# Edge stage of a graph network: a subtraction moved from GpSimd to VectorE, two additions and two loads moved in their order

**Profile.** One profiled execution on the slowest core, in us unless ns is written; L12 is line 12 of the kernel. 1 busy time (PEld: TensorE's weight loads), 2 busy tenths in 40 slices (PEclk: granted clock), 3 DMA queues, 4 the chain that ended last, 5 costly groups with the idle time before them and its releaser, 6 DMA issues. The chain is left out here.

```text
span 2390.4 us, 57771 instructions
## 1 busy us (share of the span) xinstructions
PE 2100.4 (88%) x13709; PEld 1664.7 (70%) x13710; DVE 1857.6 (78%) x5305; ACT 1384.5 (58%) x2593; POOL 1444.9 (60%) x1488
## 2 busy tenths in 40 slices
PE   3785799999999999999999999676199999999998
PEld 1674566666666666666666666575199999999998
DVE  7576799999999999999999999576256656656654
ACT  0344676777767777767777776266244444444443
POOL 0454777777777777777777777256624435434422
PEclk6898899999999999999999999887599999999999
DMA  4554777777777778777887777553333233233222
GB/s 132 106 163 113 212 227 227 228 231 228 227 230 226 233 224 234 222 230 229 229 230 223 234 226 214 175 179 130 138 54 74 43 80 73 39 81 78 38 43 44
DMA packets 282769, 391.30 MB, mean 164 GB/s; under 512 B 74486, under 2 KB 212230, under 8 KB 282592
## 3 DMA queue, kind: packets, MB, share of 16 engines
q0 software_dynamic: 93216, 267.31, 39.9%
q1 hardware_dynamic: 182448, 117.02, 17.8%
q10 hardware_dynamic: 7056, 6.43, 1.0%
HBM read 333.89 MB, written 57.74 MB: 164 GB/s over the span
## 5 line engine op out<-in xcount | busy, mean ns | idle before, releaser
L1046 POOL DMA_INDIRECT kv_in<-kv_table,src_i x864 | 820.5, 950 | 273.3 <-issue 205.8
L1208 DVE TENSOR_TENSOR kv_in<-kv_in,dkv 128x1024 f32<-128x1024 f32 x432 | 525.8, 1217 | 23.0 <-ACT dkv L1087 20.1
L1087 ACT ACTIVATE dkv<-dkv 128x1024 f32<-128x1024 f32 x432 | 435.2, 1007 | 82.6 <-PE dkv L1125 67.1
L1165 PE MATMUL agg_ps<-kv_in,onehot 128*128 128x256 f32 x1728 | 450.1, 383 | 1.1 <-DVE onehot L1226 1.1
L1875 POOL DMA_INDIRECT out_x<-weighed,row_i x106 | 164.5, 1552 | 404.0 <-DVEq L2057 373.8
L1983 ACT ACTIVATE h_ps<-h_ps,b_cols 128x256 f32<-128x256 f32 x424 | 171.3, 446 | 302.6 <-PE h_ps L1935 302.5
L1236 DVE CUSTOM_DVE_ANT_0 kv_in<-kv_in,q_ps 128x256 f32<-128x256 f32 x864 | 326.3, 414 | 24.9 <-PE q_ps L1150 21.5
L1165 PEld LDWEIGHTS agg_ps<-kv_in,onehot 128*128 128x128 f32 x1728 | 295.0, 189 | 34.9 <-issue 1.9
L1226 DVE TENSOR_SCALAR onehot<-iota_free,meta_in,factor 128x128 f32<-128x128 f32 x864 | 270.3, 371 | 16.5
L1149 PEld LDWEIGHTS q_ps<-q_hi,onehot_t 128*128 128x128 f32 x864 | 162.1, 188 | 161.4 <-issue 161.4
L1149 PE MATMUL q_ps<-q_hi,onehot_t 128*128 x864 | 268.7, 333 | 3.1 <-issue 2.9
(11 more groups left out here) (315 smaller groups left out, 4601.8 us busy)
## 6 DMA issues: line engine op xcount, KB each, us to landing
rel_in<-rel_rows SPq DMA_DIRECT2D x216, 128.0 KB
ea_in<-in_edge_attr_t SPq DMA_DIRECT2D x864, 32.0 KB
xs<-slot_x SPq DMA_DIRECT2D x55, 272.0 KB
kv_in<-kv_table,src_i POOLq DMA_INDIRECT x864, 3.5
kv_table<-kv_out SPq DMA_DIRECT2D x49, 256.0 KB
w_raw<-in_w POOLq DMA_DIRECT2D x12, 1024.0 KB
agg<-in_x SPq DMA_DIRECT2D x7, 896.0 KB, 10.8
res_table<-agg ACTq DMA_DIRECT2D x49, 128.0 KB
```

The source lines that it names most:

```text
L1046: pool.indirect_dma_start(kv_in[:, u, :], None, kv_table, bass.IndirectOffsetOnAxis(ap=src_i[:, h, u:u + 1], axis=0)) \
L1087: act.activation(dkv[:, p % 3, :, :], dkv[:, p % 3, :, :], ACT.Silu).then_inc(dkv_silu[p % 3], 1)
L1165: mm = pe.matmul(agg_ps[:, ds(slot, D)], onehot[:, p % 3, k, :], kv_in[:, 2 * p + k, D:2 * D], start=False, stop=(p == PAIRS - 1 and k == 1))
L1208: dve.tensor_tensor(kv, kv, dkv[:, p % 3, :, :], ALU.mult).then_inc(kv_made[p % 3], 1)
```

**Timings so far.**

| | before |
|---|---|
| median of 3 runs | 2394.5 us |
| profiled execution, its own time | 2392.14 us |
| span of the trace | 2390.4 us |
| granted TensorE clock, 600 to 1200 us | 1.00 |
| 600 to 1200 us: VectorE busy | 575.35 us |
| 600 to 1200 us: ScalarE busy | 425.61 us |
| 600 to 1200 us: GpSimd busy | 472.66 us |
| GpSimd low parts, `ea_lo`, 128x256, one | 748 ns |
| VectorE `kv_in` times `dkv`, 128x1024, one | 1217 ns |

**Reference program.**

```python
dk = silu(edge_attr @ Wdk.T + bdk)             # 100000 x 256, from 64 attributes
dv = silu(edge_attr @ Wdv.T + bdv)
attn = sum(q[dst] * k[src] * dk, axis=1)
attn = silu(attn) * cosine_cutoff(edge_weight)
msg = v[src] * dv * attn[:, None]
agg = segment_sum(msg, dst, num_segments=N)
```

**Modification.** GpSimd's subtraction `ea_lo = ea_in - ea_hi` is issued on VectorE, after the logits of every second pair, three pairs ahead of its use. The two additions to `agg` go from the third pair (after its product and factor) to the end of the second pair (after its logits). SyncE loads the block offsets and the meta columns of a half step ahead of its last two pairs of loads and not behind them. The VectorE loop is unrolled in another phase, with the same operations.

```diff
@@ SyncE
                     for p in range(PAIRS):
+                        if p == PAIRS - 2:
+                            if not isinstance(half, int):
+                                sp.wait_ge(added, 2 * half - 2)
+                            with nc.allow_non_contiguous_dma(reason="twelve numbers"):
+                                sp.dma_start(blocks_in[:, h, :], item_tab[1, ds(half * U, U)].unsqueeze(0)) \
+                                    .then_inc(blocks_landed[h], 16)
+                            sp.dma_start(meta_in[:, h, :, :].rearrange("p k u -> p (k u)"),
+                                         meta_cols[ds(half, 1), :, U:3 * U].rearrange("a p m -> (a p) m")) \
+                                .then_inc(meta_landed[h], 16)
...
-                    (the same lines behind the loop over p)
@@ GpSimd
-                def rest_of_edges(half, g):
-                    group_done(pool, ea_rounded, half, g)
-                    pool.sem_inc(gate_pool, 1)
-                    two = slice(2 * g, 2 * g + 2)
-                    pool.tensor_tensor(ea_lo[:, two, :], ea_in[:, two, :], ea_hi[:, two, :].bitcast(F32),
-                                       ALU.subtract).then_inc(ea_split[g], 1)
...
-                        if p % 2 == 0:
-                            rest_of_edges(half, p // 2)
@@ VectorE
+                def rest_of_edges(half, g):
+                    group_done(dve, ea_rounded, half, g)
+                    two = slice(2 * g, 2 * g + 2)
+                    dve.tensor_tensor(ea_lo[:, two, :], ea_in[:, two, :], ea_hi[:, two, :].bitcast(F32),
+                                      ALU.subtract).then_inc(ea_split[g], 1)
...
-                def half_step(h, half):
-                    for p in range(PAIRS):
+                AHEAD = 3
+
+                def steps(h, half, pairs, following):
+                    for p in pairs:
                         products(h, half, p)
                         factors(before(h, half, p, 1))
-                        add(before(h, half, p, SUM_LAG))
                         one_hots(before(h, half, p, 1))
                         logits(h, half, p)
+                        add(before(h, half, p, SUM_LAG - 1))
+                        if p % 2:
+                            if p + AHEAD < PAIRS:
+                                rest_of_edges(half, (p + AHEAD) // 2)
+                            elif following:
+                                rest_of_edges(half + 1, (p + AHEAD - PAIRS) // 2)
```

**Effect.** The edit saved 1.0% of the run time.

The changed kernel takes 2370.3 us (median of 4 runs, 2365.93 to 2373.2) against 2393.36 us for the kernel before (4 runs): a ratio of 0.9895, 95% interval 0.9874 to 0.9917. It is 23 us faster; 19 us had been forecast.

The account below looks back on a forecast made before the run. It took VectorE to bound the edge stage once TensorE's wait vanished: a step of 17.3 us falls to about 17.05, and 72 x 0.27 = 19 us saved gives 2375 us, range 2352 to 2400.

Parts of the forecast that it names:

- TensorE's wait of 0.73 us a step vanishes: Edge stage, before the matmul that clears the sums: TensorE's wait for two VectorE additions, 0.73 us a step, should vanish.
- VectorE sets the step afterwards: Edge stage: TensorE's own work is no limit below about 16.6 us a step, which leaves VectorE as the limit.
- The subtraction costs VectorE 1.0 to 1.2 us a step: Edge stage, VectorE: three subtractions of 128x256 a step, 0.33 to 0.4 us each, add 1.0 to 1.2 us.
- GpSimd's contention gives 0.73 us a step back: Edge stage, VectorE: factors no longer held by GpSimd's subtraction return 0.12 us a pair, 0.73 us a step.
- Busy time 16.9 to 17.1 us, idle 0.1 to 0.3 us, step 17.05 us: VectorE per six pairs in the edge stage: these busy and idle times, the step about 17.05 us, 0.27 us shorter.
- a little: Edge stage, VectorE's one-hots: some time also comes back without GpSimd's subtraction; no size given.
- The loads in the middle gain nothing: Earlier block and meta loads: claimed to gain nothing by themselves, since they end no wait in the edge stage.

**Why the prediction was right.**

The main cause is the place of the two additions to `agg`. They stood behind the third pair's product and factor, and TensorE waited 0.73 us a step of 17.31 us for them before it could clear the sums. Moved to the end of the second pair, with the subtraction still on GpSimd, they made the kernel 29 us faster (2365.3 against 2394.3 us), more than the 23 us of the whole change, and the wait went to zero. That run also had the loads in their new place, which are worth nothing measurable, and the VectorE loop in its new unrolling, which no run tested by itself.

In the old order the step is TensorE's work and its wait for the additions, in each of three runs: 16.56 and 0.73 us in the kernel before (step 17.31), 16.55 and 0.57 us with the subtraction moved and the additions late (17.11), 16.57 and 0.43 us with the subtraction left out of the kernel before (17.00). In the new order it is VectorE's work and 0.3 us: 16.70 and 0.28 us in the changed kernel (16.98), 16.58 and 0.29 us with the subtraction on GpSimd (16.87).

The points of the prediction, one by one:

- **TensorE's wait of 0.73 us a step vanishes.** Right. The idle time before the clearing matmul went from 25.6 us in 600 to 0.0. With the additions put back and the subtraction left on VectorE it was 0.57 us a step again and the kernel took 2378.8 us.
- **VectorE sets the step afterwards.** Right in the main, with a limit. It is busy 590.02 of 600 us, and all but 0.3 us of the rest is the short gap before its one-hots. But with the subtraction all but left out, its busy time fell by 0.67 us a step and the step by only 0.30 us (ratio 0.982 against 0.9895 for the changed kernel, some 18 us): TensorE, busy 98% of that run, is close behind, and VectorE began to wait for ScalarE's silu (11.7 us of 600). Of the time that VectorE is given back, less than half shows.
- **The subtraction costs VectorE 1.0 to 1.2 us a step.** Right: three times 0.34 us from start to next start, 1.02 us, though its recorded mean is 418 ns; the record overlaps the next instruction.
- **GpSimd's contention gives 0.73 us a step back.** Right: the factors fell from 56.4/34.67 = 1.63 to 32.9/35.34 = 0.93 us a step, 0.70 us. That the cause is GpSimd's subtraction was shown by adding one that nothing reads and nothing waits for: factors and one-hots rose by 2.1 us a step and the kernel took 2522.0 us.
- **Busy time 16.9 to 17.1 us, idle 0.1 to 0.3 us, step 17.05 us.** Measured 16.70, 0.28 and 16.98 us. Busy time is 0.2 us less than the low end. With each VectorE instruction of the trace counted from its start to the next one's start, without idle time, the subtractions added 1.01 us a step, the factors gave back 0.62 (the 0.70 above includes overlap with the next instruction), the one-hots 0.22 (3.35 to 3.13) and the rest 0.07. So the term that was mis-sized is the one-hots, for which the prediction had "a little" and no number. Only 0.08 of the 0.22 came back when the subtraction was left out of the kernel before (3.27 us); what gave the rest was not found. The gain of 0.33 us a step in place of 0.27 makes 24 instead of 19 us. That the forecast of the time came so near is in part luck: the middle of the prediction's own terms, 17.0 us busy and 0.2 us idle, is a step of 17.2 us and a gain of 8 us, and it took 17.05 us, near their low end, without saying why.
- **The loads in the middle gain nothing.** Right: put back, the kernel took 2371.5 us.

What the prediction did not see is that the two moves are not independent. The times of the four combinations: old place and GpSimd 2394.3, old place and VectorE 2378.8, new place and GpSimd 2365.3, new place and VectorE 2370.3 us (the last was measured apart from the others, beside a kernel before of 2393.4 us; with the loads put back it was 2371.5 us on the chip of the first three). In the old order moving the subtraction gains 16 us, in the new order it costs 5 to 6, barely outside the intervals (a ratio of 0.9867, 0.9851 to 0.9883, against 0.99, 0.9884 to 0.9917); the traces have 0.11 us a step more, which are 8 us. Seen from the other side, moving the additions gains 29 us with the subtraction on GpSimd and only 7 to 8 us with it on VectorE; the two gains do not add up. The reason is to be seen in the old timeline: the factor ahead of the additions was itself held by GpSimd's subtraction, 0.60 instead of 0.15 us, and so lay on the way to TensorE's wait. Taken away, the wait was 0.57 us, or 0.43 us with the subtraction left out of both engines. Once the additions stand early, that path is gone, and 1.02 us of subtraction on VectorE stands against 0.93 us of contention (six factors of 310 in place of 155 ns, with the subtraction on GpSimd and the additions early): an exchange that brings nothing.

How GpSimd holds VectorE is told by which instructions stretched. Factors and one-hots, which have all their tensors in SBUF, did; the products (1217, 1214 and 1213 ns before, after and with the spare subtraction) and the logits (414, 414 and 412 ns), which have one operand in PSUM, did not. The Trainium skill, page "SBUF — State Buffer", section "Who interferes with whom", says that a VectorE instruction with two SBUF inputs, or a `tensor_scalar` in a two-port mode, shares a port pair with a GpSimd instruction that reads SBUF, as an exclusive lock, and that one with at most one SBUF input outside those modes does not contend. By that rule, the traces agree for the factors, the products and the logits; that the one-hots, a `tensor_scalar`, run in such a mode is in keeping with their stretching but is shown by no row. The page gives no size for this kernel; the runs do: a subtraction of 0.75 us on GpSimd cost VectorE 0.25 us on average before the change, one of 0.74 us with the additions moved 0.31 us (factors alone), and a spare one of 0.63 us in the changed kernel 0.73 us.

A count in the traces, 600 to 1200 us, shows part of the difference: before the change 71 of 104 GpSimd subtractions had a stretched factor beside them (0.35 us longer on average) and 31 had nothing stretched, while every spare one had a stretched instruction beside it, and more than half had both one-hots of a pair.

Still open: why the spare subtraction hit them so regularly, and by more than its own recorded length; that GpSimd's gathers and VectorE lock into a phase is a guess that no run tested.

**What to carry to other kernels.**

When two engines are both busy 96% of a loop, look for the one place in it where one waits for the other, and move what it waits for ahead of long work that it doesn't need: here the same instructions, with two of them earlier, gave more than the whole change. Moving work off a helper engine onto the busiest one is worth trying only against a measured contention cost; try each move of a change alone, since one that gains 16 us before the other is made may cost 5 us after it.

**What the hardware showed that was not expected.**

In these runs the cost of a GpSimd subtraction to VectorE went by what it met on VectorE and not by its length: 0.25 us each for one of 0.75 us, 0.73 us each for one of 0.63 us, in a loop in which VectorE has the additions in another place and its own subtraction besides. A pair of one-hots of 0.60 us took 1.45 us.

A matmul that waits costs TensorE a little beyond the wait: the clearing matmul shows 498 to 500 ns in the three runs in which it waited and 397 to 409 ns in the five in which it did not. From its start to the start of the next matmul the traces have 0.34 us in the kernel before and 0.23 us in the changed one, so it is a tenth of a microsecond a step and not only a matter of how its end is recorded.
